# Which engine scales rows to integers: a gated attention and expert kernel on one core

**Profiler page.** One profiled execution on the slowest core, in us unless ns is written; L12 is line 12 of the kernel. 1 busy time (PEld: TensorE's weight loads), 2 busy tenths in 40 slices (PEclk: granted clock), 3 DMA queues, 4 the chain that ended last, 5 costly groups with the idle time before them and its releaser, 6 DMA issues.

```text
span 547.1 us, 8061 instructions
## 1 busy us (share of the span) xinstructions
PE 389.4 (71%) x2313; PEld 257.8 (47%) x2314; DVE 314.9 (58%) x517; ACT 204.2 (37%) x311; POOL 241.9 (44%) x225
## 2 busy tenths in 40 slices
PE   1356366557565747550039999999999999999991
PEld 1244344444354424340026666666666666666650
DVE  4797999998999877878972322322222322222320
ACT  0333358235714580744412333333333333333330
POOL 2411745583658455216430444444454444444322
PEclk9998768786865685765559999999999999999996
DMA  6917314671473147681020444554444454444533
GB/s 253 424 52 290 115 39 154 193 316 38 153 218 137 40 153 266 260 294 83 0 78 19 78 77 77 87 91 89 78 77 80 85 93 87 77 77 83 89 40 38
DMA packets 19309, 68.08 MB, mean 124 GB/s; under 512 B 2464, under 2 KB 2464, under 8 KB 16224
## 3 DMA queue, kind: packets, MB, share of 16 engines
q0 software_dynamic: 8736, 20.45, 21.1%
q1 hardware_dynamic: 6864, 40.13, 19.8%
q10 hardware_dynamic: 3696, 7.34, 3.6%
HBM read 49.04 MB, written 18.87 MB: 124 GB/s over the span
## 4 chain that ended last, share of the span: by engine, by line
PE 55%; DVE 23%; issue 9%; POOL 6%; ACT 3%; DMA 2%; POOLq 0%; DVEq 0%; ACTq 0%
PE pH L1313 26%; PE pY L1330 13%; PE pA L1300 3%; PE pA L1092 3%; DVE a L593 2%; PE pB L1321 2%; POOL w_hi L370 2%; POOL w_hi L396 2%; PE pB L1092 2%; DVE x_in L819 2%; PE pY L1209 2%; DVE s_col L617 1%; DVE a L782 1%; DVE first_space L581 1%; POOL w_lo L375 1%
## 5 line engine op out<-in xcount | busy, mean ns | idle before, releaser
L1313 PE MATMUL pH<-w_hi,first_space 128*128 x624 | 148.1, 316 | 2.7 <-DVE first_space L848 2.7
L1313 PE MATMUL pH<-w_lo,first_space 128*128 x312 | 98.6, 316 | 0.0
L854 DVE SCALAR_TENSOR_TENSOR csc_bc<-pH,first_space 128x352 f32<-128x352 f32 x39 | 20.4, 524 | 106.1 <-ACT first_space L1052 106.1
L1313 PEld LDWEIGHTS pH<-w_hi,first_space 128*128 128x128 f16 x624 | 61.6, 99 | 34.8 <-issue 3.4
L1330 PE MATMUL pY<-w_hi,first_space 128*128 x234 | 76.0, 379 | 1.5 <-DVE first_space L859 1.5
L859 DVE TENSOR_TENSOR first_space<-pB,first_space 128x384 f16<-128x384 f32 x39 | 21.7, 557 | 70.0 <-ACT first_space L1056 70.0
L454 POOL DMA_INDIRECT rows<-x_in,turn_ix x33 | 52.5, 1591 | 17.9 <-issue 17.9
L1052 ACT ACTIVATE first_space<-pH 128x352 f32<-128x352 f32 x39 | 18.1, 463 | 112.2 <-PE pH L1313 112.2
L1092 PE MATMUL pA<-ident,xn 128*128 128x128 f32 x128 | 28.0, 394 | 32.9 <-DVE xn L558 19.2
L1062 ACT ACTIVATE x_in<-pY,y_tmp 128x512 f32<-128x512 f32 x39 | 26.8, 687 | 58.5 <-PE pY L1330 58.5
L458 POOL COPY turn_ix<-y_tmp 128x2 uint32 (+1 forms) x34 | 6.2, 184 | 92.6 <-ACT x_in L1062 65.4
(11 more groups left out here) (195 smaller groups left out, 741.4 us busy)
## 6 DMA issues: line engine op xcount, KB each, us to landing
w_stage<-wexp SPq DMA_DIRECT2D x7, 1408.0 KB, 6.7
w_stage<-wexp SPq DMA_DIRECT2D x7, 768.0 KB, 6.4
x_in<-x_t SPq DMA_DIRECT2D x4, 1024.0 KB, 6.9
w_hi<-w_turned SPq DMA_DIRECT2D x4, 1024.0 KB, 8.4
w_hi<-w_t SPq DMA_DIRECT2D x4, 1024.0 KB, 6.0
w_hi<-x_t SPq DMA_DIRECT2D x4, 1024.0 KB, 6.8
rows<-w_hi ACTq DMA_DIRECT2D x4, 1024.0 KB, 4.5
xn_rows<-w_lo ACTq DMA_DIRECT2D x3, 1024.0 KB, 8.7
```

The lines of the kernel that those rows point to most:

```text
L1313: last = pe.matmul(pH[part][:, 0:H], xs[:, k, :], weights(ws, e, lo, lo + H), start=(k == 0 and m == 0), stop=(k == KD - 1 and m == 2))
```

**Old kernel.**

| what | value |
|---|---|
| time, median of 3 executions | 548.99 us (548.7 to 549.0) |
| profiled execution, span | 547.1 us |
| TensorE matmul busy | 389.4 us (71%) |
| VectorE busy | 314.9 us (58%) |
| GpSimd busy | 241.9 us (44%) |
| ScalarE busy | 204.2 us (37%) |
| mean granted TensorE clock | 0.852 |

**Task.**

```python
def _smooth_quant_linear(x, w):
    amax_x = jnp.max(jnp.abs(x), axis=0)
    amax_w = jnp.max(jnp.abs(w), axis=0)
    s = jnp.sqrt(jnp.maximum(amax_x, EPS) / jnp.maximum(amax_w, EPS))
    s = jnp.maximum(s, EPS)
    xs = x / s
    ws = w * s
    x_scale = jnp.maximum(jnp.max(jnp.abs(xs), axis=-1, keepdims=True), EPS) / QMAX
    w_scale = jnp.maximum(jnp.max(jnp.abs(ws), axis=-1, keepdims=True), EPS) / QMAX
    x_q = jnp.clip(jnp.round(xs / x_scale), -QMAX, QMAX)
    w_q = jnp.clip(jnp.round(ws / w_scale), -QMAX, QMAX)
    return x_q @ w_q.T * x_scale * w_scale.T

def _expert_forward(xe, guw, dw):
    h = _smooth_quant_linear(xe, guw)
    gate, up = jnp.split(h, 2, axis=-1)
    a = jax.nn.silu(gate) * up
    return _smooth_quant_linear(a, dw)
...
x = x + jnp.tanh(g_xattn[0]) * _L0_xattn_ref(_layernorm(x, axis=-1), fside_BxS2xS2_0, ctx_1024)
x = x + jnp.tanh(g_ffn[0]) * _L0_ffn_ref(_layernorm(x, axis=-1), L0_ffn_Wg, L0_ffn_W1, L0_ffn_W2, L0_ffn_W3)
return x
```

**Modification.** VectorE no longer scales to integers the normalised rows (all four tiles of 128x512), two of the four weight tiles (128x512) and the gated rows (four tiles of 128x256). ScalarE does so with an Identity activation that has the scale and the constant as operands. In ScalarE's list the rows stand ahead of the copies of the turned rows, the four weight tiles stand where two stood, and the gated rows stand behind the copy of the logits (in the last round ahead of `split_high(B)`). TensorE waits on one semaphore less.

```diff
--- before.py
+++ after.py
@@ -38,7 +38,6 @@
 NB = 12
 NA = 15
 XV = 2
-WV = 2
 N_CONST = 13
 LATE = 3
 EARLY = E - LATE
@@ -193,7 +192,7 @@
             return pH[t] if t < 2 else pA[3 - t]
 
         names = """consts_a consts_v consts_m x_in_s w_in_s wT_in_s c_in_s cT_in_s res_in_s g_in_s wg_in_s zero_s
-            x_stats x_aggr x_var_s x_rstd_s xn_s aw_s awc_s awr_s ax_s ratio_s sraw_s scol_s sinv_s xsv_s wqv_s
+            x_stats x_aggr x_var_s x_rstd_s xn_s aw_s awc_s awr_s ax_s ratio_s sraw_s scol_s sinv_s xsv_s
             invbc_s sbc_s xs_s ws_s xsmax_s xsc_s xrq_s wsmax_s wsc_s wrq_s xq_s wq_s
             tA tA_v tA_a wqT_s xqT_s wscbc_s mm1 h_s silu_s a_s
             ac_s acc_s acr_s aa_s ratio2_s s2raw_s s2col_s s2inv_s is2_s as_s cs_s asmax_s asc_s arq_s
@@ -553,10 +552,6 @@
                 v.tensor_scalar(x_sc[:, :], xs_max[:, :], EPS, 1.0 / QMAX, ALU.max, ALU.mult).then_inc(s["xsc_s"], 1)
                 wait(v, "xsc_s", b + 1)
                 v.reciprocal(x_rq[:, :], x_sc[:, :]).then_inc(s["xrq_s"], 1)
-                wait(v, "xrq_s", b + 1)
-                for t in range(T):
-                    v.tensor_scalar(xn[:, t, :], xn[:, t, :], x_rq[:, t:t + 1], ROUND, ALU.mult, ALU.add).then_inc(s["xq_s"], 1)
-
             def first_weight_scale(b):
                 for t in range(0, T, 2):
                     wait(v, "ws_s", T * b + t + 2)
@@ -567,10 +562,6 @@
                 wait(v, "wsc_s", b + 1)
                 v.reciprocal(w_rq[:, :], w_sc[:, :]).then_inc(s["wrq_s"], 1)
 
-                wait(v, "wrq_s", b + 1)
-                for t in range(WV):
-                    v.tensor_scalar(w_in[:, t, :], w_in[:, t, :], w_rq[:, t:t + 1], ROUND, ALU.mult, ALU.add).then_inc(s["wqv_s"], 1)
-
             def first_scaled(b, t):
 
                 wait(v, "mm1", T * b + t + 1)
@@ -625,11 +616,6 @@
                 v.tensor_scalar(a_sc[:, :], as_max[:, :], EPS, 1.0 / QMAX, ALU.max, ALU.mult).then_inc(s["asc_s"], 1)
                 wait(v, "asc_s", b + 1)
                 v.reciprocal(a_rq[:, :], a_sc[:, :]).then_inc(s["arq_s"], 1)
-
-            def second_a_quant(b):
-                wait(v, "arq_s", b + 1)
-                for t in range(T):
-                    v.tensor_scalar(a[:, t, :], a[:, t, :], a_rq[:, t:t + 1], ROUND, ALU.mult, ALU.add).then_inc(s["aq_s"], 1)
 
             def second_quant_c(b):
                 v.wait_ge(s["crq_s"], b + 1)
@@ -716,7 +702,6 @@
                 second_a_max(b)
                 if more:
                     first_smooth(b + 1)
-                second_a_quant(b)
 
             first_stats(0)
             first_norm(0)
@@ -741,7 +726,6 @@
             first_ratio(1)
             second_a_max(0)
             first_smooth(1)
-            second_a_quant(0)
             with v.Fori(1, B - 1) as b:
                 both(b)
             both(B - 1, more=False)
@@ -909,6 +893,18 @@
                 wait(act, "ws_s", T * b)
                 act.activation(s_bc[:, :], pA[1][:, :], ACT.Copy).then_inc(s["sbc_s"], 1)
 
+            def first_quant_x(b):
+                wait(act, "xrq_s", b + 1)
+                for t in range(T):
+                    act.activation(xn[:, t, :], xn[:, t, :], ACT.Identity, bias=round_col[:, 0:1],
+                                   scale=x_rq[:, t:t + 1]).then_inc(s["xq_s"], 1)
+
+            def second_quant_a(b):
+                wait(act, "arq_s", b + 1)
+                for t in range(T):
+                    act.activation(a[:, t, :], a[:, t, :], ACT.Identity, bias=round_col[:, 0:1],
+                                   scale=a_rq[:, t:t + 1]).then_inc(s["aq_s"], 1)
+
             def first_quant_rows(b):
                 wait(act, "mm1", T * b)
 
@@ -918,7 +914,7 @@
 
             def first_quant(b):
                 wait(act, "wrq_s", b + 1)
-                for t in range(WV, T):
+                for t in range(T):
                     act.activation(w_in[:, t, :], w_in[:, t, :], ACT.Identity, bias=round_col[:, 0:1],
                                    scale=w_rq[:, t:t + 1]).then_inc(s["wq_s"], 1)
                 for k in range(KD):
@@ -990,16 +986,19 @@
             act.wait_ge(s["gate_t_s"], 1)
             first_broadcast(0)
             split_high(0)
+            first_quant_x(0)
             first_quant_rows(0)
             first_quant(0)
             first_silu(0, range(T))
             second_broadcast(0)
+            second_quant_a(0)
             first_broadcast(1)
             second_quant_rows(0)
 
             def both(b, more=True):
                 second_quant_c(b - 1)
                 second_quant(b - 1)
+                first_quant_x(b)
                 first_quant_rows(b)
                 first_quant(b)
                 split_high(b)
@@ -1012,6 +1011,7 @@
                 store_rows(b - 1)
                 second_broadcast(b)
                 second_logits(b - 1)
+                second_quant_a(b)
                 if more:
                     first_broadcast(b + 1)
                 else:
@@ -1127,8 +1127,7 @@
                     transpose_chunk(pA[k % 2], xn, k).then_inc(s["tA"], 1)
 
             def first_weights(b):
-                wait(pe, "wqv_s", WV * (b + 1))
-                wait(pe, "wq_s", (T - WV) * (b + 1))
+                wait(pe, "wq_s", T * (b + 1))
                 for k in range(KD):
                     if k < 2:
                         wait(pe, "xqT_s", KD * b + 3 + k)
```

**Predicted.** It took a chain of waits from engine to engine, no engine alone, to set the attention rounds' pace. 2.7 us plus 1.7 in each of three rounds made 7.8; with 3.5, 11.3, taken as 11: 560.0 us, between 555.5 and 563.5.

**Outcome.** Run time went up by 2.1%.

The changed kernel took 558.6 us (median of four executions, 557.7 to 560.54) where the kernel before took 548.85 us beside it (546.19 to 549.0). The ratio on record, which is not the quotient of the two medians (1.0178), is 1.0213 with a 95% interval of 1.0172 to 1.0254: slower, beyond the noise, and whether by more than 2% the interval leaves open. The profiled execution of the changed kernel is the fastest of its four, 557.7 us, with a span of 556.0 us, so its trace shows 8.9 us of growth over the trace before and not the whole of it.

The account below looks back on a forecast made before the run.

Parts of the forecast that it names:

- its terms of 1.3, 0.3 and 0.2 us: Attention rounds, each later round: 1.3 us for the rows' pass, 0.3 for the added weight tiles, 0.2 for the broadcast.
- The rows' pass: Between the rows' scale and TensorE's turns: ScalarE takes about 2.9 us against VectorE's 1.67, about 1.3 us in each round.
- The last round's order: Last round, ScalarE: gated rows now ahead of the expert-weight casts, so the copy starts at about 227.3, not 223.75: 3.5 us.
- Little gain from a shorter VectorE list: Attention rounds: taking the gated rows off VectorE gains little, as its list runs earlier and then waits for GpSimd again.
- The strongest case for a faster kernel: Rival: VectorE's list sets the pace and loses 1.67 + 1.15 us in each of three rounds, 540.5 us; chance of faster 0.05.
- The first round: First attention round: nothing hides the rows' pass or the weight tiles' 1.4 us; 2.7 us in all.
- The middle rounds: Second and third attention rounds: rows, mostly hidden weight tiles and broadcast together cost 1.7 us each.
- The 0.3 us for the weights: Later rounds: the two added weight tiles cost 1.4 us, mostly hidden by second products and residual, counted at 0.3 us each.
- The 0.2 us for the broadcast behind the gated rows: Attention rounds: the broadcast standing behind the gated rows costs 0.2 us a round.
- The weights in the last round: Last attention round: the added weight tiles were counted at 0.3 us, as in the other later rounds.

**Why the prediction came out near, and which steps missed.**

The forecast was 560.0 us, from 555.5 to 563.5; the kernel took 558.6 us, and 2.13% more than before (1.72 to 2.54%). The main cause is that three passes were moved onto ScalarE in places where the next engine waits for them, while the VectorE time that they freed stood behind other waits: TensorE began to turn the rows 1.25 us later in each of the four rounds, and the stretch behind the last gated rows' scale grew by 3.4 us.

That the sum came so near owes something to luck. In a second trace of the changed kernel the stretches of the forecast grew by 10.1 us, where 11.3 had been summed, and another 1.2 us of growth behind the last residual, for which nothing had been counted, brought the span to 11.1 us over the trace before (the start, ahead of the first rows' scale, was 0.15 us shorter). Behind the last residual's first product the eight traces of this case range from 317.4 to 319.9 us. The sum is also loose by itself: its terms of 1.3, 0.3 and 0.2 us make 1.8 for a later round and not 1.7.

- **The rows' pass, forecast at 1.3 us in each of four rounds: right for TensorE's start, too much for what reached the end of the middle rounds.** Four tiles of 128x512 take ScalarE 2.93 us, and took VectorE 1.67, between the rows' scale and TensorE's turns; these began 3.2 us behind the scale in every round, and 1.9 before. TensorE's wait ahead of them grew from 10.29 to 11.54 us in the first round. With the rows alone back on VectorE the middle rounds were shorter by 0.86 and 0.73 us and the last by 1.3, about 4.1 us with the 1.25 of the first round, and the kernel took 1.0102 of the time before, where the whole change took 1.0213. Of the Trainium skill, the page "ScalarE: Activation LUTs" (What ACT_TABLE_LOAD costs) states 186 ns + 0.833 ns an element for an activation and about 93 ns more for each per-partition operand. For 512 elements and two such operands this is about 0.80 us, an estimate by that page of the Trainium skill, and the trace agrees with 802 ns.
- **The last round's order, forecast at 3.5 us: right in size, with one row misread.** The stretch behind the gated rows' scale grew from 7.22 to 10.59 us, 3.4 us. ScalarE waited 3.73 us for the scale, ran the gated rows, and then 3.91 us of expert-weight casts ahead of the copy that TensorE needed. With the casts moved ahead of the gated rows, and nothing else, the stretch was 8.64 us; with the gated rows back on VectorE it was 6.55 us and the kernel took 1.0119. So about 2.0 us are the order. Of the 1.4 us left, 0.9 are ScalarE's longer pass (2.07 us against 1.15), and the other 0.5 are the casts again: placed first, they still ran when the scale came, and ScalarE began the gated rows 0.72 us behind its start, where VectorE had begun them 0.21 behind it. The prediction had the casts done before the scale was known in the kernel before; there they ended at 222.64 us and the scale at 221.31, and what they were ahead of is the copy, at 223.75.
- **Little gain from a shorter VectorE list: right.** In the loop the row scale ended with GpSimd's weight scaling before the change (125.67 and 125.65 us) and after it (127.78 and 127.75). VectorE's wait for the second products grew from 4.8 to 16.1 us. The strongest case for a faster kernel, that VectorE's list sets the pace and the freed time gives 540.5 us, fails on these rows, and on each of the three parts: giving any one of them back to VectorE, as the gated rows, the rows or two weight tiles, left the kernel at 1.0102 to 1.0124.
- **The first round, forecast at 2.7 us: missed by the profiled execution, met by the next.** It grew by 0.7 us in the first trace and 2.4 us in the second. Both show what was forecast on TensorE's waits, 1.25 us more for the rows and 1.36 for the weights; in the first execution TensorE then made the same turns in less time (16 in 3.36 to 3.40 us, not 3.77, and eight in 1.09, not 1.97).
- **The middle rounds, forecast at 1.7 us each: too high.** They grew by 1.61 and 0.93 us, and 1.56 and 0.93 in the second trace. All of it lies ahead of the residual's first product; behind that the two rounds took 46.95 and 46.84 us, and 46.89 and 46.88 before. So the two small terms failed. The 0.3 us for the weights is hidden: TensorE does wait 0.98 and 0.90 us for them, but VectorE, still at the residual, takes up TensorE's products 1.0 us after they are done, and with two weight tiles back on VectorE the rounds took 54.76 and 54.56 us, not less than 54.44 and 54.42. The 0.2 us for the broadcast behind the gated rows came to 0.1 or less: from the gated rows' scale to the next rows' scale it is 11.29 and 11.28 us, and 11.19 and 11.23 before. Of the 1.61, 0.7 us are TensorE's pace in the kernel before, whose second round reached the residual's first product in 5.94 us and its third in 6.61.
- **The weights in the last round were put too low.** 0.3 us was counted. The expert casts stand behind the weight tiles in ScalarE's list, and there the path runs through ScalarE: with the weight tiles back on VectorE the last gated rows' scale came 0.84 us sooner. Moved alone, they made the gated product 0.58 us later, so the term is 0.6 to 0.8 us. As a whole this stretch grew by 1.80 us, and 1.7 had been counted.

What stays open is the exact share of the weights: moved alone they cost 2.0 to 4.0 us, while the trace of that run against the one before shows 0.7 us over the span; TensorE's pace alone moved the first round by 1.7 us between two executions of the changed kernel. Nor do the timed runs divide the cost among the parts: the three given back one at a time return about 3% together, where the change cost 2.1 to 2.2%, and the intervals are wide enough for that.

**What to carry to other kernels.**

Moving work from the busiest engine to an idle one is worth what the first engine's next instruction can do with the time; read what that instruction waits for before counting a gain. A pass that stands between a scale and the engine that turns the rows put its whole difference in length, 1.25 us, ahead of that engine in every round here, and 0.7 to 1.3 us of it reached the end of a round. In an engine's program order, put work that needs no late input ahead of the wait: the 3.91 us of casts cost 2.0 us less there than behind it. Mind also when such work ends, for here it ended 0.6 us behind the scale and still cost 0.5 us.

**What the runs showed of the hardware.**

A VectorE instruction on 128x4 elements can take as long as what GpSimd has left to do. In the changed kernel VectorE came to the second weights' scale 0.35 us behind the start of GpSimd's scaling of the rows, where it came 0.99 us behind it before, and the instruction took longer (VectorE's timeline, third and last round):

```profile
119.81 0.94 DVE L635 TENSOR_SCALAR c_sc<-cs_max 128x4 f32<-128x4 f32 x1
...
222.95 0.17 DVE L635 TENSOR_SCALAR c_sc<-cs_max 128x4 f32<-128x4 f32 x1
```

The same line takes 0.17 us in the last round, where GpSimd is idle, and 0.94 in the third, where GpSimd's scaling of the rows began at 119.46:

```profile
119.46 2.49 POOL L363 TENSOR_TENSOR xn<-xn,first_space 128x512 f32<-128x512 f32 x2 [0.94 <-ACT first_space L891]
```

The first of its two tiles ends near 120.7, and the scale at 120.75. In the kernel before, where GpSimd's scaling of the rows began at 117.35, it took 0.31 us:

```profile
118.34 0.31 DVE L649 TENSOR_SCALAR c_sc<-cs_max 128x4 f32<-128x4 f32 x1
```

It came later there and had less to wait for. The 1.93 us that the gated rows had taken VectorE here went into GpSimd: 1.17 us of waiting ahead of the maximum `cs_max` and 0.63 us more at this line. From the gated rows' scale to the next instruction on the rows VectorE took 4.31 us before and 4.36 after. The Trainium skill's page "SBUF — State Buffer" (SBUF: two separate sides) says that VectorE in some modes and GpSimd share a pair of ports as an exclusive lock, held for a whole instruction; the 0.94 us here and the 1.25 us of the rows' scale, each ending with a GpSimd tile, agree with it.

TensorE's pace in the first round differed between two executions of the same program with the same waits. For the turns of the rows and of the weights, 16 in 3.36 to 3.40 us or in 3.77, the granted clock does not explain it. Over the rows' turns it read 1.00, which is 2.4 GHz, in both executions. Between 40 and 44 us, just behind TensorE's wait of 3.50 us, it read 0.50, which is 1.2 GHz, up to 42 us and 1.00 from 43 us in the execution with the faster turns, a mean of 0.65, and 1.00 throughout in the other, by the windows of the changed kernel's two traces (us, length, busy time and count of PE, PEld, DVE, ACT, POOL, granted clock, DMA share, GB/s):

```profile
40.00:44.00 4.00, 3.76 (x20) 3.12 (x20) 0.31 (x4) 2.28 (x4) 1.01 (x1) 0.65 0.68 281
```

```profile
40.00:44.00 4.00, 3.64 (x17) 3.04 (x17) 0.34 (x4) 2.10 (x4) 1.01 (x1) 1.00 0.70 290
```

For the eight turns of the gated rows, behind a wait of 4.23 us, the clock and the pace go together: 1.09 us at 1.00 (51.9 to 53.0 us) in the first execution, 1.97 us at 0.50 (52.6 to 54.7 us) in the second. What sets the pace of the others was not tried. It moves a single trace by 1 to 2 us, which is why a part of this size was read from stretches and timed executions together.
